# First products of the tail in three float32r parts, the last unit's turn among the squares, and a new slot table

**Profile.** How to read it: one execution, slowest core, us unless ns; L and a number is a source line. 1 busy time by engine, 2 the same in 40 slices (tenths; PEclk the granted TensorE clock), 3 DMA queues, 4 the chain that set the end, 5 groups by cost and what they waited for, 6 DMA issues and landing times. The chain is left out here.

```text
span 2674.7 us, 89003 instructions
## 1 busy us (share of the span) xinstructions
PE 2523.1 (94%) x35336; PEld 1185.6 (44%) x35336; DVE 2423.9 (91%) x5448; ACT 2421.3 (91%) x6760; POOL 1486.5 (56%) x1822
## 2 busy tenths in 40 slices
PE   5899999999999999999999999999999999988999
PEld 1344444444444444444444444444444443446777
DVE  6999999999999999999999999999999999963333
ACT  5999999999999999999999999999999999972222
POOL 3577766565565665655656556566566656544000
PEclk7999999999999999999999999999999999999999
DMA  4122222211122112121121122111221212100000
GB/s 130 60 73 73 69 69 70 65 57 54 57 69 64 47 54 65 57 73 55 53 65 46 55 84 69 60 51 53 65 67 54 69 38 59 47 14 17 16 17 24
DMA packets 98913, 152.87 MB, mean 57 GB/s; under 512 B 17856, under 2 KB 81088, under 8 KB 88896
## 3 DMA queue, kind: packets, MB, share of 16 engines
q1 hardware_dynamic: 97936, 146.26, 17.9%
q10 hardware_dynamic: 560, 0.92, 0.1%
HBM read 92.58 MB, written 41.94 MB: 50 GB/s over the span
## 5 line engine op out<-in xcount | busy, mean ns | idle before, releaser
L891 ACT ACTIVATE ex<-sc,negmax 128x512 f32<-128x512 f32 x3072 | 2096.2, 767 | 14.9 <-DVE negmax L713 10.5
L713 DVE TENSOR_REDUCE negmax<-sc 128x1 f32<-128x512 f32 x3072 | 1920.0, 674 | 37.5 <-PE sc L1020 36.0
L1020 PE MATMUL sc<-kb,qb 96*32 96x512 bf16 x12288 | 1048.6, 385 | 92.4 <-ACT ex L891 72.3
L891 ACT ACTIVATION_READ_ACCUMULATOR ex<-sc,negmax 128x1 f32 x3072 | 883.8, 288 | 0.0
L1038 PE MATMUL mean<-ex,rw 128*32 128x512 f32 x6144 | 790.0, 594 | 7.6 <-ACT ew L897 7.6
L1020 PEld LDWEIGHTS sc<-kb,qb 96*32 96x32 bf16 x12288 | 321.4, 94 | 996.7 <-ACT ex L891 862.6
L536 POOL TENSOR_TENSOR rw<-sel_sb,zinv 128x256 f32<-128x256 f32 x384 | 236.0, 615 | 681.1 <-DVE zinv L719 680.6
L1038 PEld LDWEIGHTS mean<-ex,rw 128*32 128x32 f32 x6144 | 189.1, 110 | 147.4 <-issue 69.8
L1027 PE MATMUL m<-hc,pt 128*32 128x129 f32 x6144 | 205.6, 274 | 13.6 <-DVE pt L724 13.5
L1027 PE MATMUL m<-h2t,w_sb 128*32 128x512 f32 x1536 | 201.5, 595 | 2.8 <-ACT relu L942 1.6
L1027 PE MATMUL m<-w_sb,relu 128*32 128x128 f32 x6144 | 200.4, 272 | 0.8 <-ACT relu L942 0.8
(11 more groups left out here) (114 smaller groups left out, 2405.4 us busy)
## 6 DMA issues: line engine op xcount, KB each, us to landing
kb<-qk_split SPq DMA_DIRECT2D x288, 128.0 KB
qb<-qk_split SPq DMA_DIRECT2D x568, 64.0 KB
qk_split<-kp SPq DMA_DIRECT2D x144, 128.0 KB, 2.1
qk_split<-qp SPq DMA_DIRECT2D x141, 128.0 KB, 1.8
hc<-hs SPq DMA_DIRECT2D x48, 256.0 KB, 2.7
xin<-x SPq DMA_DIRECT2D x16, 256.0 KB, 2.9
fh_raw<-fh SPq DMA_DIRECT2D x2, 1024.0 KB, 5.2
y_kept<-xin SPq DMA_DIRECT2D x8, 256.0 KB, 2.0
```

The source lines that it names most:

```text
L713: nc.vector.tensor_reduce(negmax[:, s % RT:s % RT + 1], sc[s % NS][:, :], AX, ALU.max, negate=True) \
L891: nc.scalar.activation(ex[:, s % ET, :], sc[s % NS][:, :], ACT.Exp, bias=negmax[:, c:c + 1], accum_out=zsum[:, c:c + 1]).then_inc(exp_read ...
L1020: ins = nc.tensor.matmul(sc[s % NS][h * QS:h * QS + QS, :], qb[t % 2][:, h % 2, g, h // 2, r:r + QS], kb[t % 2][:, g, h // 2, :], start=Tr ...
```

**Starting point.**

| what | value |
|---|---|
| median of 3 runs | 2676.74 us (2676.27 to 2677.5) |
| profiled execution, its own time | 2676.46 us |
| its span, first to last instruction | 2674.7 us |
| PE busy | 2523.1 us (94%) |
| DVE busy | 2423.9 us (91%) |
| ACT busy | 2421.3 us (91%) |
| POOL busy | 1486.5 us (56%) |
| mean granted PE clock | 0.994 of full speed |

**Reference program.**

```
scores = einsum('blhd,bmhd->bhlm', q, k) / sqrt(8)
w_avg  = softmax(scores).mean(over heads)
new_w  = softmax(w_avg + rel)            # rel falls with the distance of two positions
h1 = ln(h + new_w @ h);  h2 = ln(h1)
h  = ln(h2 + relu(h2 @ w1.T + b1) @ w2.T + b2)
```

```
h = silu(_tlin(x, w1_w, w1_s)) * _tlin(x, w2_w, w2_s)      # 128 -> 512, twice
h = gelu(_tlin(h, h1_w, h1_s));  h = gelu(_tlin(h, h2_w, h2_s))   # 512 -> 512, twice
return _tlin(h, w3_w, w3_s)                                # 512 -> 128
```

**Patch.**

1. For b >= 2, `net_first` makes each product from three float32r matmuls (high weights by high input, high by low, low by high) in place of one float32 matmul. DVE splits the two weights once (`split_first`: two casts, two subtractions of 128 x 512) and each input (`split_input`: one cast, one subtraction). For sequences 2 and 3 this stands behind the gate of the last head_gate step, for the later pairs behind `net_next`. The eight new tiles share memory with the exponentials' buffer, so the split waits for the last unit's sums.
2. For b >= 2 the low part of stage 0's input is subtracted by POOL (semaphore `g_low`), chunk by chunk, behind all its slots; DVE keeps the cast.
3. PE: two chunks of the next pair, not one, stand between the two `net_out`. `last_turn(47)` moves from ahead of `net_out(1)` to behind the stage-0 squares of sequence 2, with a wait for both first `net_last`; `last_keep(47)` moves on ACT behind the gelus of those squares. `net_out(1)` now waits for the last unit's `added` and seven copies.
4. DVE: the gates of both sequences of a pair come first, then both `net_last`.
5. Most entries of STEP are new.

The core of the diff:

```diff
-    "up": (146, 151, 156, 158),
-    "relu": (146, 150, 153, 157),
+    "up": (147, 150, 156, 158),
+    "relu": (145, 150, 153, 158),
-    "relative": (35, 55, 74, 78),
+    "relative": (30, 56, 73, 78),
-    "split_q": (213, 223, 233, 233),
-    "split_k": (211, 222, 222, 229),
+    "split_q": (224, 224, 227, 233),
+    "split_k": (231, 236, 237, 240),
-    "head_high": (0, 3, 18, 25, 30, 32, 38, 53),
+    "head_high": (0, 0, 0, 0, 0, 14, 23, 63),
-    "head_first": (66, 66, 70, 70, 73, 76, 78, 79),
-    "head_silu": (64, 65, 65, 67, 67, 73, 84, 92),
-    "head_gate": (63, 69, 71, 71, 74, 76, 78, 85),
-    "head_square": (75, 83, 87, 93, 94, 97, 110, 112, 112, 125, 127, 135, 141, 157, 179, 192),
+    "head_first": (66, 66, 69, 70, 75, 76, 79, 93),
+    "head_silu": (69, 70, 72, 72, 73, 78, 85, 93),
+    "head_gate": (64, 66, 70, 71, 73, 79, 83, 84),
+    "head_square": (75, 85, 86, 93, 94, 97, 111, 114, 118, 119, 129, 133, 142, 146, 159, 208),
...
+            for b in range(2, B):
+                par = b % 2
+                for c in range(CH):
+                    gp.wait_ge(g_high, (b // 2 * 4 + par) * CH + c + 1)
+                    nc.gpsimd.tensor_tensor(hid_lo[par][:, c, :], hid[par][:, c, :], hid_hi[par][:, c, :].bitcast(f32),
+                                            ALU.subtract).then_inc(g_low, 1)
...
+                if b >= 2 and stage == 0:
+                    return
...
+            def split_first():
+                dve.wait_ge(summed, U * NQ)
+                for i, w in enumerate((fw1_sb[:, :], fw2_sb)):
+                    nc.vector.tensor_copy(fw_hi[i][:, :], w).then_inc(fw_high, 1)
+                    dve.wait_ge(fw_high, i + 1)
+                    nc.vector.tensor_tensor(fw_lo[i][:, :], w, fw_hi[i][:, :].bitcast(f32), ALU.subtract).then_inc(fw_split, 1)
...
+                            nc.tensor.matmul(dst[:, :], fw_hi[i][:, cols_c], yt_hi[b % 2][:, :], start=True, stop=False)
+                            nc.tensor.matmul(dst[:, :], fw_hi[i][:, cols_c], yt_lo[b % 2][:, :], start=False, stop=False)
+                            nc.tensor.matmul(dst[:, :], fw_lo[i][:, cols_c], yt_hi[b % 2][:, :], start=False, stop=True) \
+                                .then_inc(g_mm, 1)
...
                 net_first(b)
+                net_first(b + 1)
                 net_last(b - 2)
-                net_first(b + 1)
                 net_last(b - 1)
                 net_next(b)
                 net_next(b + 1)
+                if b + 2 < B:
+                    split_input(b + 2)
+                    split_input(b + 3)
...
-                    net_first(b, range(1, CH))
+                    net_first(b, range(2, CH))
...
+                            if (k, stage) == (2, 0):
+                                pe.wait_ge(g_scaled, 2)
+                                last_turn(U - 1)
                 net_out(b)
                 if b + 2 < B:
-                    net_first(b + 2, range(1))
-                if b == 0:
-                    last_turn(U - 1)
+                    net_first(b + 2, range(2))
                 net_out(b + 1)
```

More of the change, by code:

```diff
@@ L52 @@
[L52 to L56, removed]
+    "transpose_mean": (30, 54, 68, 79),
+    "relative": (30, 56, 73, 78),
+    "attend": (40, 59, 76, 82),
+    "residual": (40, 64, 76, 81),
+    "stats0": (73, 76, 79, 82),
+    "spread": (83, 98, 176),
+    "power": (84, 114, 179),
     "apply0": (85, 86),
-    "norm1_weight": (88,),
-    "norm1_bias": (88,),
+    "norm1_weight": (87,),
@@ new lines @@
+    "split_k": (231, 236, 237, 240),
+    "last_weight": (183,),
+    "last_bias": (193,),
+    "last_add": (196,),
+    "last_stats": (191,),
+    "last_spread": (196,),
+    "last_power": (204,),
+    "last_apply": (204,),
+    "last_turn": (204,),
+    "last_keep": (203,),
+    "first_stats": (3, 3, 5, 7),
+    "first_spread": (11,),
+    "first_power": (15,),
+    "first_apply": (14, 19),
+    "first_turn": (47,),
+    "first_out": (46,),
+    "first_token": (45,),
+    "first_project": (50, 56),
@@ L182, in build @@
         hs = sb("hs", [P, B, NT, E])
+        parts = ctx.enter_context(ExitStack())
+        fw_hi = [parts.enter_context(nc.sbuf_tensor(f"fw_hi{i}", [P, F], f32r)) for i in range(2)]
+        fw_lo = [parts.enter_context(nc.sbuf_tensor(f"fw_lo{i}", [P, F], f32r)) for i in range(2)]
+        yt_hi = [parts.enter_context(nc.sbuf_tensor(f"yt_hi{i}", [P, S], f32r)) for i in range(2)]
+        yt_lo = [parts.enter_context(nc.sbuf_tensor(f"yt_lo{i}", [P, S], f32r)) for i in range(2)]
+        parts.close()
         ex = sb("ex", [P, ET, S])
@@ L760, in net_first, with split_input @@
                     net_gate(b, c)
+            def split_first():
[4 more added lines that the diff above has]
+                    nc.vector.tensor_tensor(fw_lo[i][:, :], w, fw_hi[i][:, :].bitcast(f32), ALU.subtract).then_inc(fw_split, 1)
+            def split_input(b):
+                par, yt = b % 2, hs[:, b, :, :].rearrange("p t e -> p (t e)")
+                dve.wait_ge(net_in, b + 1)
+                if b >= 4:
+                    dve.wait_ge(g_mm, (b - 1) * 2 * CH)
+                nc.vector.tensor_copy(yt_hi[par][:, :], yt).then_inc(yt_high, 1)
+                dve.wait_ge(yt_high, b - 1)
+                nc.vector.tensor_tensor(yt_lo[par][:, :], yt, yt_hi[par][:, :].bitcast(f32), ALU.subtract).then_inc(yt_split, 1)
             def net_split(b, c):
@@ L846, in _ @@
                         net_gate(*divmod(n, CH))
+                        if n == 2 * CH - 1:
+                            split_first()
+                            split_input(2)
+                            split_input(3)
                     for _ in due("head_split", n, g, j):
@@ L1094, in net_first @@
                     wait_later(pe, g_hid, max(b * CH + c - 1, 0))
[L1095 to L1098, removed]
+                    cols_c = slice(c * P, c * P + P)
+                    for i, (dst, w) in enumerate(((first_banks[c % 2], fw1_sb), (value_banks[c % 2], fw2_sb))):
+                        if b < 2:
+                            nc.tensor.matmul(dst[:, :], w[:, cols_c], yt, start=True, stop=True).then_inc(g_mm, 1)
+                        else:
+                            nc.tensor.matmul(dst[:, :], fw_hi[i][:, cols_c], yt_hi[b % 2][:, :], start=True, stop=False)
+                            nc.tensor.matmul(dst[:, :], fw_hi[i][:, cols_c], yt_lo[b % 2][:, :], start=False, stop=False)
+                            nc.tensor.matmul(dst[:, :], fw_lo[i][:, cols_c], yt_hi[b % 2][:, :], start=False, stop=True) \
+                                .then_inc(g_mm, 1)
             squares = []
             def net_square(b, stage, c):
-                par, v = b % 2, b // 2
+                par = b % 2
                 if c == 0:
                     pe.wait_ge(weights_split, stage * CH + CH)
-                    pe.wait_ge(g_split, v * (4 * CH) + (2 * stage + par) * CH + CH)
+                    pe.wait_ge(*((g_split, (2 * stage + par) * CH + CH) if b < 2 else
+                                 (g_split, (b + 2) * CH + CH) if stage else (g_low, (b - 2) * CH + CH)))
                 if len(squares) == 1:
@@ L1121, in net_out @@
                 pe.wait_ge(out_loaded, 32)
-                if b < 2:
-                    pe.wait_ge(*((net_in, B) if b else (res_ready, U * NT)))
+                if b == 0:
+                    pe.wait_ge(res_ready, U * NT)
+                if b == 1:
+                    pe.wait_ge(added, U)
+                    pe.wait_ge(net_in, B - 1)
                 wait_later(pe, g_scaled, b - 1)
```

64 lines of the change are left out of this document (28 added, 36 removed).

**Outcome.** The edit saved 0.88% of the run time.

The changed kernel takes 2653.64 us (median of 6 runs, 2651.95 to 2654.4) against 2676.88 (6 runs, 2675.6 to 2677.63): a ratio of 0.9912, 95% interval 0.9902 to 0.9922. The forecast was 2656.4 in 2651 to 2666. The profiled execution took 2653.39 us, its span is 2651.5.

The account below looks back on a forecast made before the run. ACT was taken to bound the long stage with score tiles, PE the head behind it. Gains of 7.4 + 9.7 + 2.5 + 0.5 = 20.1 us off 2676.46 gave 2656.4 us, range 2651 to 2666.

Parts of the forecast that it names:

- Pairs 4/5 and 6/7: Later sequence pairs of the head, behind the scores: 62.7 us each against 66.4, 3.7 gained each, 7.4 together.
- the loop through two banks: Head's first-product chunks: products, silu, gate and PE's fresh start set the pace, 3.17 us for two chunks.
- POOL's lock: Head's later pairs: DVE casts wait for POOL's subtraction and hold the next gate; six chunks taken as 9.3, not 9.06.
- Pair 2/3: Head, from `net_out(0)` to `net_out(2)`: 73.49 us become 63.8 with the moved turn, a gain of 9.7 (8 to 10.5).
- The head's first pair: PE's slots ahead of `net_out(0)`: the new order removes part of 5.8 us of waits, gain 2.5 (-2 to 3.3).
- The splits, costed at nothing: DVE's `split_first` and two `split_input`, some 4.5 us behind the first pair's last gate: covered by PE's work, cost 0.
- End of the scores: One `weights_up` moves behind the last unit's last exponential, so the scores end 0.5 us earlier.
- I take 0: New slots in the stage with score tiles: no change expected, a gain of 1 us to any loss.
- A: Head chunks: POOL's subtraction holds casts more than assumed, 1.8 us lost in each of three pairs, 2662 us; chance 0.15.
- B: Head's start: DVE's splits or gate stay delay the last unit's norms; 2.5 gained becomes -2, 2661 us; chance 0.14.
- C: Score stage: new slots make DVE or POOL late in each unit, starving ACT; at 1.5 us each 2696 us; chance 0.06.
- D: Head: products save nothing as gates set the pace, removed waits return at sequence 2's gate; about 2672 us; chance 0.05.

Follow-up runs that it names:

- turn back: The changed kernel with the last unit's turn and its copy again ahead of the second `net_out`, which waits for all eight copies: 2661.91 us, ratio 0.9944.
- three banks: The changed kernel with three bank pairs in place of two for the first products of b >= 2: 2647.09 us, ratio 0.9896.
- DVE work: The changed kernel with two more unused maxima on DVE in each of 46 units: 2663.4 us, ratio 0.9955.
- new slots alone: The kernel before with only the new STEP table; products, subtraction, turn and the order behind the slots as before: 2670.09 us, ratio 0.9984.
- old slots: The changed kernel with the STEP table of the kernel before: 2660.21 us, ratio 0.9937.

**Why the prediction was right.**

*Pairs 4/5 and 6/7 (7.4 forecast, 7.1 measured).* The mechanism is shown by four kernels: float32 products cost 2.05 us a pair, the subtraction on DVE 0.75, one chunk between the two `net_out` 0.3, and what a pair still loses is the loop through two banks, 1.2. Of the 3.6 us gained, some 0.5 is left over; DVE's new order, the gates ahead of both `net_last`, was in no run by itself. The loop's 3.17 us for two chunks measured 3.34. With 3.34 the same arithmetic gives 9.4 for six chunks, and 62.8 for the pair. So the excess over 9.06 that I took for POOL's lock (9.3) is not the lock's: without the subtraction the loop is just as long. One term was too small and the other too large, and that they cancel is luck.

*Pair 2/3 (9.7, 9.57).* Right term by term. The 73.49 us that I started from is 73.33: I had taken one end from the timeline and the other from the chain. The six chunks measured 9.86 against 9.8, and the 0.5 that I added for POOL's late subtractions is there: without them it is 9.39. The turn back costs 8.7 us in that stretch by its wait of 5.41, turn, copy and a `net_out` at the lower clock. I had said that the work on PE just covers the norms of the last unit; in the changed kernel no wait for the gate of sequence 2 shows directly behind the second `net_out`.

*The head's first pair (2.5, 4.76).* Mis-sized, and in two pieces. `net_out(0)` started 6.4 us earlier and not about 3, with the stretches ahead of it. The waits went from 5.8 to 2.9 us. Most of the rest is the clock: in the kernel before, the first two products take 3.36 us at a granted clock of 0.55, and in the changed kernel's profile they run at full clock. That is not the table's doing: of the kernels with the new table, those whose first four products took 3.67 us need 86.99 to 87.02 from there to `net_out(0)` (the changed kernel, the turn back, the three banks, the DVE work), and those that took 5.3 us or more need 88.57 to 88.66 (subtraction on DVE, subtraction left out, one chunk between). At like clock the table is worth 3.2, about the upper bound that I gave; the other 1.6 are luck of the two profiles.

*The splits, costed at nothing.* They cost a little. With the slower first products the kernel without splits needs 87.35 us to `net_out(0)` against 88.6; with the faster ones the new slots alone, which have no splits either, need 86.42 against 87.0. With the old slots it is 91.95 with splits and 91.77 without. So 0.2 to 1.3 us of the 4.5 show.

*End of the scores and the long stage (0.5, 2.27).* The step "I take 0" for the slots of the long stage failed by 2.0 us. The waits lay in its first units, at 35 to 100 us, where the old table has 2.2 and 1.9 us of them (kernel before, old slots) and the new one 0.2 (changed kernel, new slots alone). Of the 0.5 for the moved weight copy some 0.3 remain, not measured by itself.

*The rivals.* A is refuted as priced: the casts are held, the chunks of the later pairs are not, and pair 2/3 loses 0.47 us, not 1.8. The 48 casts of the head's later pairs average 0.59 and 0.52 us by tile, against 0.42 and 0.44 without POOL's subtraction. The Trainium skill (SBUF — State Buffer, section Who interferes with whom) says that GpSimd and a VectorE cast in two-port mode exclude each other for a whole instruction, and the trace agrees. B did not come: the norms of the last unit were in time. C did not come with this table; the added DVE work shows that such waits would cost, at somewhat over half of C's price. D is refuted by the turn back and by the float32 products.

**What to carry to other kernels.**

Where a chain goes round through buffers (product, activation, gate, product again), count the loop over its banks before the busy time of any engine in it; here a third bank pair gave another 4.4 us, while taking a contended instruction out gave nothing in the same pairs. A move of one small step (a transpose of 0.44 us) out of the way of work that needs nothing from it was worth more than faster arithmetic (7.9 us against 4.6), because of the wait in front of it and the lower clock behind that wait. And a statement that an engine is never starved has to be read over the whole stage, its first units too.

**What the runs showed of the hardware.**

An idle time of 2.1 to 2.2 us ahead of the first product was followed by slow first products in six profiles and by fast ones in five, with both kinds among kernels that have the same work ahead of it. The busy time by stretch at the first products, of the kernel before, of the float32 products and of the changed kernel (start:end, length, PE, PEld, DVE, ACT, POOL, granted clock, DMA share, GB/s):

```profile
2365.40:2369.00 3.60, 3.54 (x5) 1.68 (x6) 0.00 (x0) 0.41 (x1) 0.00 (x0) 0.55 0.21 71
```

```profile
2362.50:2368.20 5.70, 5.48 (x11) 2.42 (x12) 1.28 (x6) 3.13 (x6) 1.26 (x1) 0.70 0.29 104
```

```profile
2363.00:2369.50 6.50, 5.67 (x22) 2.49 (x23) 2.56 (x8) 4.24 (x8) 1.65 (x2) 1.00 0.29 91
```

The granted clock of these stretches is 0.55, 0.70 and 1.00. The difference is worth 1.7 us in the first four products (5.37 against 3.67). What decides it stays open, and so does its part in the spread of 2.5 us between the runs of one kernel.

DVE's addition of two SBUF operands in `net_last` (L815) took 1.14 us beside POOL's subtraction and 0.69 without it, in the groups by line and shape of the changed kernel and of the one with the subtraction left out:

```profile
L815 DVE TENSOR_TENSOR xin<-xin,out 128x512 f32<-128x512 f32 x4 | 4.6, 1138 | 0.1
```

```profile
L815 DVE TENSOR_TENSOR xin<-xin,out 128x512 f32<-128x512 f32 x4 | 2.8, 693 | 0.1
```
